# A graph attention layer on eight cores: new orders of the stages, residual rows in runs of 4 KB, row sums that can stop at 18 and 20 slots, and the ELU's argument on ScalarE

### Which function is being tuned?

```python
# x: (8192, 128) float32; adj: (8192, 8192) int32, sparse, the first rows much fuller than the rest
h = jnp.maximum(_layernorm(x), 0.0)
hW = h @ W
e = leaky_relu((hW @ a_src)[:, None] + (hW @ a_dst)[None, :], 0.2)
valid = (adj > 0) & (hW.sum(axis=1) != 0)[None, :]
att = jnp.where(valid, softmax(jnp.where(valid, e, -1e9), axis=1), 0.0)
L = valid.sum(axis=1)
attention = jnp.where(att >= 1e-4, att, 0.0) * L[:, None]
attention = jnp.where((att.max(axis=1) > 1e-4)[:, None], attention, 0.0)
return x + elu(hW + attention @ hW)
```

### What was edited?

The orders of VectorE, ScalarE and TensorE are new. The residual rows of tiles 1 to 8 are read from x itself, where they lie together for each partition (8 rows of 512 bytes, 4 KB), in place of a separate copy of them in 512-byte rows. The sum over a group's slots, cut off at the first allowed length that covers the need, gets two more lengths, 18 and 20, where the group has 24 slots. The ELU's argument min(y, 0) moves from VectorE to ScalarE, as Relu(-y) with the sign turned in the exponential. A slot's weight is one instruction, root times gain times kept attention, in place of two. Several increments and waits of VectorE's own semaphore are dropped in the decoding, scores and weights.

```diff
-SUM_ENDS = {24: (6, 8, 10, 12, 14, 16, 24), 32: (12, 14, 16, 20, 24, 32), 16: (6, 8, 10, 12, 16)}
+SUM_ENDS = {24: (6, 8, 10, 12, 14, 16, 18, 20, 24), 32: (12, 14, 16, 20, 24, 32), 16: (6, 8, 10, 12, 16)}
...
-VECTOR_ORDER = """chunk 0, chunk 1, chunk 2, variance 0, chunk 3, variance 1, root 0, chunk 4, root 1, variance 2,
-    spread 0, chunk 5, root 2, variance 3, keys 0, root 3, decode 0, own 0, need 0, keys 1, spread_scores 0, decode 1, need 1, scores 0, keys 2, weights 0,
-    keys 3, decode 2, need 2, add 0, scores 1, neg 0, keys 4, elu 0, weights 1, add 1, neg 1, keys 5, elu 1, decode 3,
-    scores 2, need 3, weights 2, keys 6, add 2, add 3, neg 2, keys 7, elu 2, decode 4, scores 3, need 4, weights 3,
-    add 4, add 5, neg 3, keys 8, elu 3, decode 5, scores 4, need 5, weights 4, add 6, add 7, scores 5, weights 5,
-    neg 4, add 8, neg 5, elu 4, elu 5"""
+VECTOR_ORDER = """chunk 0, chunk 1, chunk 2, variance 0, chunk 3, root 0, variance 1, chunk 4, root 1, variance 2, spread 0, chunk 5,
+    variance 3, root 2, keys 0, root 3, decode 0, need 0, keys 1, spread_scores 0, decode 1, need 1, scores 0, own 0,
+    weights 0, keys 2, keys 3, decode 2, need 2, add 0, elu 0, scores 1, weights 1, add 1, keys 4, elu 1,
+    keys 5, scores 2, decode 3, need 3, weights 2, add 2, add 3, keys 6, elu 2, keys 7, decode 4, scores 3,
+    need 4, weights 3, add 4, add 5, keys 8, elu 3, decode 5, scores 4, need 5, weights 4, add 6, add 7,
+    scores 5, weights 5, add 8, elu 4, elu 5"""
...
-    copy 21, copy 22, evict 20, evict 21, evict 22, mask 1.1, mask 1.2, mask 1.3, mask 2.0, mask 2.1, mask 2.2,
-    mask 2.3, mask 3.0, mask 3.1, mask 3.2, softmax 0, mask 3.3, mask 4.0, mask 4.1, mask 4.2, mask 4.3, mask 5.0,
-    mask 5.1, expy 0, softmax 1, mask 5.2, mask 5.3, mask 6.0, expy 1, mask 6.1, mask 6.2, mask 6.3, softmax 2,
-    mask 7.0, mask 7.1, mask 7.2, mask 7.3, expy 2, mask 8.0, mask 8.1, mask 8.2, softmax 3, mask 8.3, expy 3,
-    softmax 4, softmax 5, expy 4, expy 5"""
-TENSOR_ORDER = """unit 0, unit 1, unit 2, unit 3, unit 4, unit 5, unit 6, unit 7, unit 8, unit 9, unit 10, unit 11, unit 12,
...
+    copy 21, evict 20, copy 22, roots 3, evict 21, evict 22, mask 1.1, mask 1.2, mask 1.3, mask 2.0, mask 2.1,
+    mask 2.2, mask 2.3, mask 3.0, softmax 0, mask 3.1, mask 3.2, mask 3.3, mask 4.0, mask 4.1, mask 4.2, expy 0,
+    mask 4.3, mask 5.0, softmax 1, mask 5.1, mask 5.2, mask 5.3, expy 1, mask 6.0, mask 6.1, softmax 2, mask 6.2,
+    mask 6.3, mask 7.0, mask 7.1, mask 7.2, mask 7.3, expy 2, mask 8.0, softmax 3, mask 8.1, mask 8.2, mask 8.3,
+    expy 3, softmax 4, softmax 5, expy 4, expy 5"""
...
-    x_rows = nc.dram_tensor("x_rows", (NTILE, P, D), FP32, kind="ExternalInput").ap()
+    x_spread = nc.dram_tensor("x_spread", (P, D), FP32, kind="ExternalInput").ap()
...
             def load_spread(_):
-                sp.dma_start(x_own[:, 0, :], x_rows[0, :, :]).then_inc(x_spread_in, 16)
+                sp.dma_start(x_own[:, 0, :], x_spread).then_inc(x_spread_in, 16)
 
             def load_own(_):
 
-                sp.dma_start(x_own[:, 1:, :], x_rows[1:, :, :].rearrange("t p d -> p t d")).then_inc(x_own_in, 16)
+                sp.dma_start(x_own[:, 1:, :], x_nodes[:, OWN_AT:NT, :]).then_inc(x_own_in, 16)
                 sp.dma_start(x_res[:, :], x_heavy).then_inc(x_res_in, 16)
...
             def expy_stage(n):
-                R, T, b = rows_of(GROUPS[n][0]), len(GROUPS[n]), n % 2
-                act.wait_ge(negy_ready, n + 1)
+
+                tiles, R, T, b = GROUPS[n], rows_of(GROUPS[n][0]), len(GROUPS[n]), n % 2
+                if n == 0:
+                    act.wait_ge(y_ready, 1)
+                    y = y_ps.unsqueeze(1)
+                else:
+                    act.wait_ge(added, tiles[-1] + 1)
+                    y = y_sb[:, b, 0:T, :]
+                nc.scalar.activation(negy[0:R, b, 0:T, :], y, ACT.Relu, scale=-1.0).then_inc(negy_ready, 1)
                 if n >= 2:
                     act.wait_ge(out_ready, n - 1)
-                nc.scalar.activation(expy[0:R, b, 0:T, :], negy[0:R, b, 0:T, :], ACT.Exp).then_inc(expy_ready, 1)
+                act.wait_ge(negy_ready, n + 1)
+                nc.scalar.activation(expy[0:R, b, 0:T, :], negy[0:R, b, 0:T, :], ACT.Exp, scale=-1.0).then_inc(expy_ready, 1)
...
-                o.then(nc.vector.scalar_tensor_tensor(r_gain[:, 0:T], r_inv[:, 0:T], THR, r_both[:, 1, 0:T], ALU.is_gt, ALU.mult))
+                nc.vector.scalar_tensor_tensor(r_gain[:, 0:T], r_inv[:, 0:T], THR, r_both[:, 1, 0:T], ALU.is_gt, ALU.mult)
                 o.then(nc.vector.tensor_tensor(by_tile(att[:, b, ks], n), by_tile(q[:, b, ks], n),
                                                r_inv[:, 0:T].unsqueeze(2).to_broadcast([P, T, S]), ALU.mult))
                 o.settle()
                 o.then(nc.vector.scalar_tensor_tensor(keep[:, b, ks], att[:, b, ks], THR, att[:, b, ks], ALU.is_ge, ALU.mult))
+                o.settle()
                 for i, t in enumerate(tiles):
                     js = slice(i * S, (i + 1) * S)
-                    o.then(nc.vector.tensor_scalar(root_gain[:, b, js], buffer_of(n)[:, 0:S, ROOT], r_gain[:, i:i + 1], None, ALU.mult))
-                o.settle()
-                o.then(nc.vector.tensor_tensor(wts[:, b, ks], keep[:, b, ks], root_gain[:, b, ks], ALU.mult))
+                    last = nc.vector.scalar_tensor_tensor(wts[:, b, js], buffer_of(n)[:, 0:S, ROOT], r_gain[:, i:i + 1], keep[:, b, js],
+                                                          ALU.mult, ALU.mult)
+                o.then(last)
 
             def add_rows(t):
 
...
-            def neg_stage(n):
-                tiles, R, T, b = GROUPS[n], rows_of(GROUPS[n][0]), len(GROUPS[n]), n % 2
-                if n == 0:
-                    dve.wait_ge(y_ready, 1)
-                    y = y_ps.unsqueeze(1)
-                else:
-                    dve.wait_ge(added, tiles[-1] + 1)
-                    y = y_sb[:, b, 0:T, :]
-                nc.vector.tensor_scalar(negy[0:R, b, 0:T, :], y, 0.0, None, ALU.min).then_inc(negy_ready, 1)
-
...
-                        o.then(nc.vector.tensor_scalar(cells, whole, CELLS - 1, None, ALU.bitwise_and))
+                        masked = nc.vector.tensor_scalar(cells, whole, CELLS - 1, None, ALU.bitwise_and)
                         if T == 2:
+                            o.then(masked)
                             o.settle()
-                            o.then(nc.vector.tensor_scalar(cells[:, 0, :], cells[:, 0, :], float(SECOND), None, ALU.add))
+                            nc.vector.tensor_scalar(cells[:, 0, :], cells[:, 0, :], float(SECOND), None, ALU.add)
...
-                    o.settle(apart=True)
+                        last = nc.vector.tensor_tensor(mx[:, 2, ts], mx[:, 0, ts], mx[:, 1, ts], ALU.max)
+                    o.then(last)
+                    o.settle(apart=k + 8 < S)
                     if k + 8 < S:
                         o.then(nc.vector.match_replace(out=all_columns, in_to_replace=top[:, k:k + 8], in_values=all_columns, imm_value=0.0))
-                        o.settle(apart=True)
-                o.then(nc.vector.tensor_scalar(pen[:, n, T - 1, ss], top[:, ss], float(EXP_OFF), float(PEN), ALU.is_lt, ALU.mult))
+                        o.settle()
...
-            "x_rows": np.ascontiguousarray(np.stack([heavy_repeated(x_h)] + [x[r] for r in rows])),
+            "x_spread": np.ascontiguousarray(heavy_repeated(x_h)),
```

More of the change, by code:

```diff
@@ new lines @@
+SCALAR_ORDER = """clear 0, clear 1, copy 0, clear 2, copy 1, evict 0, copy 2, copy 3, evict 1, clear 3, evict 2, copy 4, copy 5,
+    evict 3, evict 4, copy 6, evict 5, copy 7, roots 0, evict 6, copy 8, evict 7, copy 9, evict 8, copy 10, mask 0.0,
+    copy 11, evict 9, evict 10, copy 12, roots 1, evict 11, copy 13, evict 12, copy 14, evict 13, copy 15, mask 1.0,
+    copy 16, evict 14, evict 15, copy 17, roots 2, evict 16, copy 18, evict 17, copy 19, evict 18, copy 20, evict 19,
+    copy 21, evict 20, copy 22, roots 3, evict 21, evict 22, mask 1.1, mask 1.2, mask 1.3, mask 2.0, mask 2.1,
[3 more added lines that the diff above has]
+    expy 3, softmax 4, softmax 5, expy 4, expy 5"""
@@ new lines @@
+TENSOR_ORDER = """unit 0, unit 1, unit 2, unit 3, unit 4, unit 5, unit 6, unit 7, unit 8, unit 9, unit 10, unit 11, unit 12, unit 13,
+    unit 14, unit 15, unit 16, pack 0.0, unit 17, unit 18, unit 19, unit 20, unit 21, unit 22, unit 23, pack 1.0,
+    pack 1.1, pack 1.2, pack 1.3, free 0, free 1, pack 2.0, pack 2.1, pack 2.2, pack 2.3, heavy_max 0, heavy_sums 0,
+    pack 3.0, pack 3.1, pack 3.2, pack 3.3, pack 4.0, pack 4.1, free 2, pack 4.2, heavy_out 0, pack 4.3, pack 5.0,
+    pack 5.1, pack 5.2, pack 5.3, pack 6.0, free 3, pack 6.1, pack 6.2, pack 6.3, pack 7.0, pack 7.1, pack 7.2,
+    pack 7.3, free 4, pack 8.0, pack 8.1, pack 8.2, pack 8.3, free 5"""
@@ L277, in build @@
         keep = sb("keep", small)
-        root_gain = sb("root_gain", small)
         wts = sb("wts", small)
```

(46 more changed lines are left out.)

4 lines of the change are left out of this document (removed).

### Where does the old version spend its time?

One profiled execution on the slowest core, in us unless ns is written; L12 is line 12 of the kernel. 1 busy time (PEld: TensorE's weight loads), 2 busy tenths in 40 slices (PEclk: granted clock), 3 DMA queues, 4 the chain that ended last, 5 costly groups with the idle time before them and its releaser, 6 DMA issues.

```text
span 208.2 us, 1982 instructions; the slowest of 8 cores (193.3 to 208.2 us)
## 1 busy us (share of the span) xinstructions
PE 95.4 (46%) x364; PEld 44.8 (22%) x364; DVE 145.7 (70%) x566; ACT 98.2 (47%) x126; POOL 112.2 (54%) x137
## 2 busy tenths in 40 slices
PE   0569979863165456764396356094057200000000
PEld 0459967720010111211031012021012000000000
DVE  1499999877860350277788970889978799878570
ACT  5746999892335247466484672590384000010100
POOL 8710021114777777711878777788845884188000
PEclk9999999999655555558558556658555855555555
DMA  4999999995999999999999999999211100010000
GB/s 95 205 294 317 339 332 350 403 326 175 277 285 323 328 317 344 350 342 335 339 309 323 340 339 344 288 336 372 84 26 26 28 6 4 25 31 2 0 26 24
DMA packets 11914, 46.91 MB, mean 225 GB/s; under 512 B 2975, under 2 KB 5616, under 8 KB 7668
## 3 DMA queue, kind: packets, MB, share of 16 engines
q1 hardware_dynamic: 8372, 40.00, 58.3%
q0 software_dynamic: 3520, 6.70, 11.0%
HBM read 45.21 MB, written 4.86 MB: 240 GB/s over the span
## 4 chain that ended last, share of the span: by engine, by line
DVE 30%; DMA 29%; PE 12%; issue 11%; POOL 9%; ACT 2%; POOLq 2%; DVEq 1%; SPq 1%; ACTq 0%
DMA adj_ring<-adj 17%; POOL gathered_rows L657 9%; PE bank L1209 6%; DMA table<-gathered_rows 5%; DVE gathered_rows L961 4%; DMA gathered_rows<-table,idx 4%; DVE gathered_rows L954 4%; DMA gathered_rows<-x 3%; PE bank L1201 3%; DVE V L1007 2%; DVE weighted L961 2%; DVE weighted L954 2%; PE bank L1236 1%; ACT mask_ring L701 1%; DVE top L1044 1%
## 5 line engine op out<-in xcount | busy, mean ns | idle before, releaser
L657 POOL DMA_INDIRECT gathered_rows<-table,idx x85 | 99.5, 1170 | 49.7 <-issue 23.2
L701 ACT ACTIVATE mask_ring<-adj_ring,neg_half 128x2048 bf16<-128x2048 int32 x33 | 65.3, 1998 | 36.8 <-DMA adj_ring<-adj 36.8
L1236 PE MATMUL bank<-mask_ring,pack_w 128*128 128x512 bf16 x132 | 54.4, 558 | 16.3 <-ACT mask_ring L701 16.3
L1236 PEld LDWEIGHTS bank<-mask_ring,pack_w 128*128 128x128 bf16 x132 | 14.4, 124 | 50.9 <-ACT mask_ring L701 26.7
L1235 PE MATMUL bank<-cell_no,cell_w 3*128 3x512 bf16 x18 | 9.8, 546 | 29.6 <-ACT mask_ring L701 29.6
L1209 PE MATMUL bank<-w_cat,uT 128*128 128x131 f32 x130 | 21.5, 305 | 3.1 <-ACT uT L710 2.4
L1209 PEld LDWEIGHTS bank<-w_cat,uT 128*128 128x128 f32 x130 | 18.7, 214 | 5.0 <-ACT uT L710 3.8
L642 POOL DMA_DIRECT2D table<-gathered_rows x6 | 3.4, 573 | 28.6 <-ACT gathered_rows L714 23.3
L954 DVE TENSOR_TENSOR gathered_rows<-gathered_rows,wts 128x3072 f32<-128x3072 f32 (+4 forms) x6 | 14.0, 2336 | 4.7 <-issue 3.8
L961 DVE TENSOR_TENSOR gathered_rows<-gathered_rows 128x128 f32<-128x128 f32 (+7 forms) x25 | 16.1, 643 | 0.9
L730 ACT ACTIVATE q<-e,neg_max 128x24 f32<-128x24 f32 (+2 forms) x9 | 2.7, 305 | 28.9 <-DVE neg_max L891 28.9
(11 more groups left out here) (138 smaller groups left out, 119.6 us busy)
## 6 DMA issues: line engine op xcount, KB each, us to landing
adj_ring<-adj SPq DMA_DIRECT2D x32, 1024.0 KB, 24.4
table<-gathered_rows POOLq DMA_DIRECT2D x5, 792.0 KB, 11.3
gathered_rows<-x SPq DMA_DIRECT2D x5, 768.0 KB, 11.8
gathered_rows<-table,idx POOLq DMA_INDIRECT x85, 6.5
adj_ring<-adj_heavy SPq DMA_DIRECT2D x1, 1024.0 KB, 17.4
x_own<-x_rows SPq DMA_DIRECT2D x1, 512.0 KB, 20.1
out<-x_own SPq DMA_DIRECT2D x3, 128.0 KB, 1.8
table<-gathered_rows POOLq DMA_DIRECT2D x1, 264.0 KB, 8.7
```

The source lines that it names most:

```text
L657: pool.indirect_dma_start(out=G[b][:, k, :], out_offset=None, in_=table[:, :], in_offset=bass.IndirectOffsetOnAxis(ap=idx[:, n, k:k + 1], ...
L701: nc.scalar.activation(mask_ring[:, r, :], adj_ring[:, r, :], ACT.Sign, bias=neg_half[:, 0:1]).then_inc(act_mask if t else heavy_mask_read ...
L1236: last = nc.tensor.matmul(bank, pack_w[:, bit, :], of_bank(cells, bk), start=False, stop=(t == 0 or c == QUARTERS - 1) and k == QC // CELL ...
```

### How fast was the old version?

| what | value |
|---|---|
| time, median of 3 | 210.73 us (210.26 to 211.44) |
| the profiled execution: its time / its span (core 6, the slowest) | 209.96 us / 208.2 us |
| spans of the eight cores | 193.3 to 208.2 us |
| busy: VectorE, GpSimd, ScalarE, TensorE matmul | 145.7, 112.2, 98.2, 95.4 us |
| 85 indirect gathers on GpSimd | 99.5 us, mean 1.17 us each |
| issue to landing: a gather, a quarter of adjacency (1,024 KB) | 6.5 us, 24.4 us (medians) |
| issue to landing of the residual rows of tiles 1 to 8 (512 KB) | 20.1 us |
| VectorE's min for the ELU (L982), two tiles | 0.29 us |

### What happened to the run time?

The edit cost 3.3% of the run time.

| | before | after |
|---|---|---|
| time, median (lowest to highest) of 10 runs each | 210.49 us (208.62 to 213.44) | 216.82 us (215.89 to 218.84) |
| ratio, 95% interval | | 1.0334 (1.0284 to 1.0384) |
| profiled execution / its span | 209.96 us / 208.2 us (core 6) | 218.52 us / 216.8 us (core 3) |
| busy on the slowest core: VectorE, GpSimd, ScalarE, TensorE | 145.7, 112.2, 98.2, 95.4 us | 137.9, 101.7, 98.5, 84.9 us |
| spans of cores 0 to 3 | 202.2, 198.2, 199.8, 204.8 us | 202.4, 214.9, 202.4, 216.8 us |

The account below looks back on a forecast made before the run. It took the path through group 3's delayed gathers and VectorE's later stages to set the end: 210.7 + 13 - 1.6 - 1.5 - 1 = 219.6 us, predicted as 219 us, range 211.5 to 223 us.

Parts of the forecast that it names:

- GpSimd waits for indices that VectorE could have made while it waited: Second half, group 3: VectorE decodes only after scores 2, indices come near 138.5 us, GpSimd stands still about 13 us.
- 13 us later for scores 3: VectorE, second half: scores 3 start near 170 to 172 us in place of 157.35 us, on the path setting the end.
- The row of gathers: GpSimd, group 3: gathers run from 124.47 us to the last at 152.76 us, taken as 28.3 us.
- The last gather's rows: Group 3, ahead of scores 3: the last gather was given 3 to 6 us to land.
- The step on what is gained: Savings from shorter sums, VectorE's shorter work and 4 KB runs: 1.6, 1.5 and 1 us off the total.
- 1.6 for 18 slots once: VectorE's sum at 18 slots instead of 24: an estimated 1.6 us less, counted once, behind scores 3.
- 1.5 for the shorter instructions and dropped waits: VectorE's min, one weight instruction and dropped waits: 0.3 to 0.5 us per group, some 1.5 us on the path.
- 1 for the 4 KB runs: Residual row loads: 4 KB runs let the adjacency come perhaps 1 us earlier.
- The outcome of 207 us: Strongest rival: the stand-still hides in VectorE's own work, only savings remain; faster by over 0.5% had chance 0.10.

### Why the forecast had the right size and half the reason

**The main cause.** The changed kernel takes 216.8 us for 210.5 us, 3.3% more, because of two places in its orders, while the rest of the change makes it faster: VectorE's scores 2 ahead of decode 3, and TensorE's free 1, the transpose that tells whether group 1's spare slots are empty, ahead of the packing of tile 2. With the three orders of before and all else of the change it took 203.8 us (ratio 0.961), so the orders cost about 7.5% (1.0334 / 0.9609). Of that, putting decode 3 back ahead of scores 2 and TensorE's free 1 back behind the packing of tile 2 brings the kernel to 205.85 us, a ratio of 0.981 to the kernel before, whose median was 211.25 us beside it. The 1 to 2% between that and 0.961 may lie in other pieces of the orders; they were not taken apart, and the two ratios come from different groups of measurements.

**Place one: GpSimd waits for indices that VectorE could have made while it waited.** This was forecast: with scores 2 first, VectorE would sit idle until group 2's rows had landed and only then decode group 3. The step holds. On core 6 VectorE waits 8.34 us, scores, decodes until 135.60 us, and GpSimd stands still for 13.26 us. Made in the kernel before and nothing else, the swap took it to 219.9 us (ratio 1.0385), with every core 6.6 to 12.1 us longer; undone in the changed kernel it gave 4.8 to 8.1 us on the cores of die 1 and brought the time from 216.8 to 213.0 us. The Trainium skill, Perfetto Trace Analysis, section "Per-instruction lifecycle", says that the queues of ScalarE, VectorE and GpSimd are strictly first in, first out. The trace agrees: decode 3, whose inputs were there, started only after scores 2 had waited its 8.34 us.

How the wait costs time is another matter than the forecast had it. It let GpSimd's whole stand-still reach VectorE. Most of it did hide in VectorE's own work: of 13.26 us on core 6 VectorE saw 3.58 us, ahead of scores 3, and on core 3 0.18 us of 13.80 us. What it couldn't hide is that the decoding, 5.5 us, no longer falls into a wait. On core 6 these two make 9.1 us, and from scores 2 to scores 3 it is 9.7 us longer with scores 2 first (35.4 us) than with decode 3 put back (25.7 us).

**The step mis-sized: 13 us later for scores 3.** Measured on core 6: 6.4 us (163.72 for 157.35 us), and only 3.5 us at the end (211.7 for 208.2 us). Four things make up the difference.
- The row of gathers was taken as 28.3 us from a gather at 124.47 us to one at 152.76 us. The first of these starts before the indices of group 3 exist (124.64 us), so it belongs to group 2; group 3's went from 125.77 us on, 27.0 us. After the change they take 25.6 us (136.04 to 161.60 us).
- The last gather's rows landed about 2 us after it started (scores 3 at 163.72 us, last gather at 161.60 us), where the forecast took 3 to 6 us. On core 6 of the changed kernel gathers issued from 150 to 170 us landed after 2.4 us in the median, with the adjacency's loads over, those from 95 to 125 us after 6.6 us.
- Scores 2 came 2.5 us earlier than before (128.27 for 130.74 us; group 2's first gather started at 95.92 us for 98.22 us), so the chain behind it started earlier than the forecast let it, which held them at the same time.
- Decode 3 took 5.5 us, not 6.

So the forecast compared a start in the new kernel with its old place as though nothing upstream moved. From scores 2 to scores 3 the swap cost 8.8 us (35.4 for 26.6 us) on core 6, of which 2.5 us had been gained ahead.

**The step missed: a core on which VectorE takes up TensorE's answer 14 us late.** The forecast spoke of group 3 alone and read core 6, the slowest before. The slowest after is core 3, 12.0 us longer. There VectorE waits 14.62 us for one transpose of TensorE, that of the partial maxima of tile 0, whose record had ended 14.5 us ahead, ScalarE waits 18.91 us for VectorE, and the masks of tile 3 and all behind them slip: decode 2 starts at 102.0 us for 95.3 us, scores 2 at 137.55 us for 131.5 us. That is 6.1 us; from scores 2 to scores 3 it loses 6.7 us more (31.3 for 24.6 us), and gains 0.8 us after, 12.0 in sum. Core 1 of the same die has the same gap, 12.6 us. The place of free 1 is what brings it at this wait: in four profiles with free 1 ahead of the packing of tile 2 it was 14.5 to 16.8 us on core 3, in five with free 1 behind it, the two on the other chip aside, 0.0 to 2.9 us. With free 1 alone put back the changed kernel took 211.8 us (ratio 1.0048), and on top of decode 3 first it went from 213.29 to 205.85 us, measured together on one chip. Moving the exponentials and sums of tile 0 back did not touch it (17.0 us of waiting on core 3, 216.1 us in all).

The new place doesn't create the lateness, it gathers and lengthens it. VectorE waits for four answers of TensorE in this stretch of core 3: free 1, the transposed maxima, the row maxima and the sums of tile 0. It took them up 4.5, 2.9, 3.6 and 0.0 us after the ends of their records in the kernel before, 11.0 us in all, and 0.0, 14.5, 2.9 and 0.0 us after them in the changed kernel, 17.5 us in all. The 6.5 us more are near the 6.1 us by which scores 2 came later. The sum is no full measure, though: in the kernel before with only scores 2 put first it was 1.3 us, and scores 2 came at 131.9 us there, no earlier.

Why VectorE starts so late stays open, and the trace doesn't tell whether the signal left late or was taken up late. With free 1 ahead, TensorE stands idle for 11.6 us from 47 us on, waiting for decode 1, and then packs three quarters of tile 2 in one burst; the delay shows 12 us and more after the burst's start, on two cores of one die. The Trainium skill, Perfetto Trace Analysis, section "Per-instruction lifecycle", says that TensorE's end in the profile is an estimate and that the signal goes out only when PSUM has acknowledged the writes. That bears on where to look: the record's end is not when the others are told. From the end of the record to VectorE's start the trace has 0.04 us on core 6 and 14.5 us on core 3 for the same instruction, so an estimate of the end from the instruction's size can't tell them apart. Nor is free 1 the only way to get it: on another chip, with decode 3 first and the whole orders of ScalarE and TensorE of before, VectorE on core 7 took up the sums of tile 0 14.3 us after the end of their record, and the kernel was still 2.4% faster than before.

**The step on what is gained.** The forecast had 4.1 us: 1.6 for 18 slots once, 1.5 for the shorter instructions and dropped waits, 1 for the 4 KB runs. With the three orders of before and all else of the change it was 7.7 us (211.54 to 203.79 us). The sum at 18 slots is 1.6 us shorter as estimated (2.56 + 3.19 us for 3.36 + 4.00 us). But it counts where group 2's sum does too: with decode 3 first, scores 3 follow VectorE's own work without a wait, and all that is saved before them moves them forward. On core 6, scores 3 are 4.7 us earlier, scores 4 6.8 us and scores 5 7.0 us. The 4 KB runs were not measured alone, and that they let the adjacency come 1 us earlier isn't shown: the load of the residual rows takes 19.0 us for 20.1 us, and the masks of tiles 3 to 5, which wait for the adjacency, start 0.0 to 1.6 us earlier on core 6 and 0.3 to 1.8 us later on core 0.

**How the total came out near.** 219 us were forecast and 216.8 measured, but on another core and by another sum, so the closeness is luck. Core 6, of which the forecast spoke, ended 3.5 us later and not 9. Core 3, which sets the time, is made of 204.8 us before, 6.1 us from the late answers that weren't in the forecast, 6.7 us from scores 2 to scores 3, where decode 3 now stands, and 0.8 us gained behind: 216.8 us. The outcome of 207 us needed the stand-still to hide in VectorE's own work. It hid for the most part, but the decoding behind the wait and the late answers cost more than the rest of the change gained.

### What carries over to other kernels?

An in-order engine that must wait anyway should do first the work that another engine's queue needs: here decoding of 5.5 us fell into the wait for the gathers when it stood ahead of it, and behind it cost 6.6 to 12.1 us per core. When an order changes, read every core and not the slowest of before, as the bound can move to one that shows a wait of its own. And measure the order and the rest of a change apart: here the orders' loss of about 7.5% hid 3.9% of gain.

### What did the runs show of the hardware?

- VectorE's instruction that waits for one result of TensorE alone started 12.6 to 16.8 us after the end of TensorE's record on cores 1 and 3, in four kernels, and 0.04 us after it on core 6 of the same runs. In the list of waits it stands as "remote", without a releaser.
- One gather in the row on GpSimd takes three times as long when it meets VectorE's large multiplication of two SBUF operands. On core 6 of the changed kernel the two rows overlap from 145.18 to 147.27 us, and the gather ends 0.87 us after the multiplication:

```profile
143.88 1.00 POOL L656 DMA_INDIRECT gathered_rows<-table,idx  x1 [0.30 <-issue]
...
144.71 2.56 DVE L963 TENSOR_TENSOR gathered_rows<-gathered_rows,wts 128x2304 f32<-128x2304 f32 x1 [1.03 <-issue]
145.18 2.96 POOL L656 DMA_INDIRECT gathered_rows<-table,idx  x1 [0.30 <-issue]
```

  The Trainium skill, SBUF — State Buffer, section "Who interferes with whom", says that VectorE and GpSimd share a pair of ports that either can lock the other out of, and that a `tensor_tensor` with both inputs in SBUF contends with GpSimd's reads. For this multiplication the trace agrees, with 2.96 us beside 1.00 us. Beside the shorter additions behind it, of two SBUF operands too, gathers took 1.00 to 1.09 us. The same section of the Trainium skill tells of a probe in which `tensor_tensor` did not stall a DMA, and infers that descriptor generation is left alone by it; the gather here was lengthened. At 24 slots, in the kernel before, the gather beside the longer 3.36 us multiplication took 3.57 us, so shorter sums shorten this too.
- A load of 512 KB in rows of 512 bytes took 20.1 us from issue to landing, in runs of 4 KB 19.0 us, amid the adjacency's traffic (19.4 us in the changed kernel): the size of the runs mattered little there.
